# Leaving out the tiles that hold only padding, and joining two blocks, in a graph layer's edge phase

**Profiler page.** How to read it: one execution, slowest core, us unless ns; L and a number is a source line. 1 busy time by engine, 2 the same in 40 slices (tenths; PEclk the granted TensorE clock), 3 DMA queues, 4 the chain that set the end, 5 groups by cost and what they waited for, 6 DMA issues and landing times. The chain is left out here.

```text
span 2114.4 us, 52302 instructions
## 1 busy us (share of the span) xinstructions
PE 1836.5 (87%) x18546; PEld 1019.2 (48%) x18546; DVE 1491.8 (71%) x3645; ACT 536.5 (25%) x1056; POOL 1494.4 (71%) x1577
## 2 busy tenths in 40 slices
PE   5988898888888888888889999999999999999945
PEld 5444444444444444444445555455555555555533
DVE  4567666666666666666667777777777777777748
ACT  2222222222222222222222222222222222222227
POOL 2777777777777777777777777777777777777700
PEclk8899999999999999999999999999999999999975
DMA  8343333333333334334333433433343333333313
GB/s 299 108 115 113 114 114 113 114 113 114 112 114 113 114 114 113 114 113 114 114 113 114 116 114 113 114 114 114 112 115 114 113 114 114 114 114 113 111 16 124
DMA packets 161824, 245.13 MB, mean 116 GB/s; under 512 B 85360, under 2 KB 104944, under 8 KB 161776
## 3 DMA queue, kind: packets, MB, share of 16 engines
q0 software_dynamic: 75264, 205.62, 33.2%
q1 hardware_dynamic: 79904, 32.36, 5.8%
q10 hardware_dynamic: 6608, 6.55, 0.9%
HBM read 231.29 MB, written 13.11 MB: 116 GB/s over the span
## 5 line engine op out<-in xcount | busy, mean ns | idle before, releaser
L449 POOL DMA_INDIRECT near_X<-up_rows,idx x1568 | 1482.7, 946 | 518.6 <-issue 515.5
L637 DVE TENSOR_TENSOR near_prod<-near_tpw_ps,near_X 128x384 f32<-128x384 f32 x1568 | 794.0, 548 | 0.0
L633 DVE TENSOR_TENSOR near_prod<-near_tpw_ps,near_X 128x256 f32<-128x256 f32 x784 | 327.8, 418 | 530.5 <-DMA near_X<-up_rows,idx 515.2
L573 ACT ACTIVATE near_hid<-near_hid_ps 128x512 f32<-128x512 f32 x588 | 351.1, 597 | 1085.4 <-PE near_hid_ps L475 572.7
L488 PE MATMUL near_tpw_ps<-table,near_hid 64*128 64x256 f32 x3136 | 451.9, 407 | 0.0
L506 PE MATMUL near_sum_ps<-near_prod,near_hot 128*24 128x256 f32 x3136 | 250.6, 391 | 203.8 <-DVE sums L647 203.8
L488 PEld LDWEIGHTS near_tpw_ps<-table,near_hid 64*128 64x128 f32 x3136 | 274.7, 189 | 195.6 <-issue 153.7
L509 PE MATMUL near_sum_ps<-near_prod,near_hot 128*24 128x128 f32 x9408 | 339.3, 277 | 0.0
L509 PEld LDWEIGHTS near_sum_ps<-near_prod,near_hot 128*24 128x24 f32 x9408 | 278.5, 105 | 69.1 <-issue 2.4
L506 PEld LDWEIGHTS near_sum_ps<-near_prod,near_hot 128*24 128x24 f32 x3136 | 61.0, 101 | 422.2 <-issue 400.4
L475 PE MATMUL near_hid_ps<-near_hid,table 128*128 128x512 f32 x392 | 234.4, 682 | 1.4 <-ACT near_hid L573 1.4
(11 more groups left out here) (128 smaller groups left out, 693.7 us busy)
## 6 DMA issues: line engine op xcount, KB each, us to landing
near_X<-up_rows,idx POOLq DMA_INDIRECT x1568
rbf<-rbf_in_dram SPq DMA_DIRECT2D x196, 64.0 KB
x<-x_cm_dram SPq DMA_DIRECT2D x12, 512.0 KB, 11.0
up_rows<-up_sb ACTq DMA_DIRECT2D x12, 512.0 KB, 4.9
out_dram<-fin_y SPq DMA_DIRECT2D x12, 512.0 KB, 2.9
idx<-src_idx_dram SPq DMA_DIRECT2D x196, 4.0 KB
sh<-sh_in_dram SPq DMA_DIRECT2D x196, 16.0 KB
table<-table_dram SPq DMA_DIRECT2D x1, 998.0 KB, 9.7
```

Source lines behind the costliest of these rows:

```text
L449: pool.indirect_dma_start(out=X[u][:, t, :], out_offset=None, in_=up_dram[:, :], in_offset=bass.IndirectOffsetOnAxis(ap=idx[u][:, t:t + 1] ...
L573: nc.scalar.activation(out[:, :], hid_ps[:, :], ACT.Silu).then_inc((act1, act2, act3)[layer], 1)
L633: nc.vector.tensor_tensor(prod[u % 2][:, t, 0::7, :], tpw_ps[b][:, :, 0::3, :], X[u][:, t, 0:C].unsqueeze(2).to_broadcast([P, 2, 2, C]), A ...
L637: done = nc.vector.tensor_tensor(prod[u % 2][:, t, 1 + 3 * n:4 + 3 * n, :], tpw_ps[b][:, :, 1 + n:2 + n, :].to_broadcast([P, 2, 3, C]), x1 ...
```

**Starting point.**

| what | before |
|---|---|
| time, median of 3 runs | 2121.63 us |
| lowest and highest | 2115.21 and 2122.09 us |
| the profiled execution's own time | 2116.3 us |
| its span | 2114.4 us |
| mean granted clock of TensorE, share of full | 0.961 |
| PE / DVE / ACT / POOL busy | 87% / 71% / 25% / 71% |

**Computes.**

```python
up0 = h0 @ W_up0
up1 = jnp.einsum('ncx,cd->ndx', h1, W_up1)
r = jax.nn.silu(edge_rbf @ M1)          # 200000 x 16 -> 200000 x 64
r = jax.nn.silu(r @ M2)
r = jax.nn.silu(r @ M3)
tpw = (r @ M4).reshape(-1, 4, C)
snd, rcv = (edge_index[0], edge_index[1])
x0 = up0[snd]
x1 = up1[snd]
sh0 = edge_sh[:, 0]
sh1 = edge_sh[:, 1:]
m0e = tpw[:, 0] * x0 * sh0[:, None] + tpw[:, 3] * jnp.einsum('ecx,ex->ec', x1, sh1) * inv3
m1e = tpw[:, 1][:, :, None] * x0[:, :, None] * sh1[:, None, :] + tpw[:, 2][:, :, None] * x1 * sh0[:, None, None]
msg0 = jax.ops.segment_sum(m0e, rcv, num_segments=n)
msg1 = jax.ops.segment_sum(m1e, rcv, num_segments=n)
...
o0 = B0 @ WB0 + sc0                      # per node: W_lin, a polynomial, WB, and a skip product
o1 = jnp.einsum('ncx,cd->ndx', B1, WB1) + sc1
...
n0 = xc * jax.lax.rsqrt(var + eps) * gamma0 + beta0       # norm over all nodes
n1 = o1 * (jax.lax.rsqrt(nrm1 + eps) * gamma1)[None, :, None]
...
x = _layernorm(x + layer(...), axis=-1)
```

**Modification.** The number of tiles that hold an edge, 1,563, is known when the kernel is built. In the last group only 3 tiles are gathered and multiplied; a bank with one such tile is multiplied for that one alone, and a bank with none gets one strip matmul (`start` and `stop` together; its one-hot matrix is zero there) so that its strip is written. In the groups before nothing is left out. `finish` adds its work to the block of the edge phase, so that no block ends between them; VectorE waits for the last node sums and squares instead. Each engine loads `misfit` once, and its three branches compare the same register. The hunks that are left out replace `with chosen(engine)` by `with path.fast(engine)` in `edges_near` and by `with path.general(engine)` in `edges_any` and `collect`.

```diff
--- before.py
+++ after.py
@@ -47,6 +47,7 @@
         self.groups = SLOTS * (-(-edges // (GE * SLOTS)))
         self.edge_tiles = self.groups * TG
         self.padded_edges = self.groups * GE
+        self.full_tiles = -(-edges // P)
         self.dump = self.rows
         self.sum_rows = self.rows + P
 
@@ -63,6 +64,25 @@
 def strip_of(bank):
 
     return STRIP * (first_tile(bank) // 2)
+
+
+class Path:
+
+
+    def __init__(self, misfit):
+        self.misfit = misfit
+        self.counts = {}
+
+    def count(self, engine):
+        if engine not in self.counts:
+            self.counts[engine] = engine.value_load(self.misfit[0:1, 0:1], min_val=0, max_val=P)
+        return self.counts[engine]
+
+    def fast(self, engine):
+        return engine.If(self.count(engine) < 1)
+
+    def general(self, engine):
+        return engine.If(self.count(engine) > 0)
 
 
 def at_least(engine, semaphore, value):
...
@@ -363,20 +383,29 @@
                 nc.tensor.matmul(count_ps[:, :], ones[:, :], far[:, 0:1], start=True, stop=True).then_inc(counted, 1)
 
         with nc.Block() as block:
+            path = Path(misfit)
             node = NodeWork(nc, top, sz, x, sums, parts)
-            edges_near(nc, block, sz, up_dram, load_edges, idx, sh, rbf, loaded, parts, lane_row, rel, strip_at, base_i,
-                       misfit, sums, node)
-            edges_any(nc, block, sz, up_dram, sums_dram, dst_pt, dst_rows, load_edges, idx, sh, rbf, loaded, parts,
-                      lane_col, base_i, misfit, sums)
-            collect(nc, block, sz, sums_dram, identity, misfit, sums, node)
-
-        finish(nc, sz, x, sums, out, identity, fold_halves, parts, eps_col, node)
-
-
-def edges_near(nc, block, sz, up_dram, load_edges, idx, sh, rbf, loaded, parts, lane_row, rel, strip_at, base_i,
-               misfit, sums, node):
+            edges_near(nc, block, path, sz, up_dram, load_edges, idx, sh, rbf, loaded, parts, lane_row, rel, strip_at,
+                       base_i, sums, node)
+            edges_any(nc, block, path, sz, up_dram, sums_dram, dst_pt, dst_rows, load_edges, idx, sh, rbf, loaded,
+                      parts, lane_col, base_i, sums)
+            collect(nc, block, path, sz, sums_dram, identity, sums, node)
+            finish(nc, block, sz, x, sums, out, identity, fold_halves, parts, eps_col, node)
+
+
+def edges_near(nc, block, path, sz, up_dram, load_edges, idx, sh, rbf, loaded, parts, lane_row, rel, strip_at, base_i,
+               sums, node):
 
     G = sz.groups
+
+    def full(g):
+
+        return min(TG, max(0, sz.full_tiles - g * TG)) if isinstance(g, int) else TG
+
+    def tiles_of(g, b):
+
+        return min(2, max(0, full(g) - first_tile(b)))
+
     w_m1, w_m2, w_m3, w_m4 = parts["w_m1"], parts["w_m2"], parts["w_m3"], parts["w_m4"]
     with ExitStack() as ctx:
         def sb(name, shape, dt=F32):
@@ -421,10 +450,6 @@
 
         n_in = 3
 
-        def chosen(engine):
-            count = engine.value_load(misfit[0:1, 0:1], min_val=0, max_val=P)
-            return engine.If(count < 1)
-
         @block.sync
         def _(sp):
             def step(i, u, k):
@@ -434,7 +459,7 @@
                 at_least(sp, prod_done, BANKS * (g - SLOTS + 1))
                 load_edges(sp, g, u)
 
-            with chosen(sp):
+            with path.fast(sp):
                 run_steps(sp, step, sz, 0)
                 sp.wait_ge(added, G)
 
...
@@ -445,13 +470,13 @@
                 pool.wait_ge(loaded[u], 16 * n_in * (i + 1))
                 at_least(pool, prod_done, BANKS * (g - SLOTS + 1))
                 clear(pool, gathers_cleared)
-                for t in range(TG):
+                for t in range(full(g)):
                     pool.indirect_dma_start(
                         out=X[u][:, t, :], out_offset=None, in_=up_dram[:, :],
                         in_offset=bass.IndirectOffsetOnAxis(ap=idx[u][:, t:t + 1], axis=0),
                     ).then_inc(gathered[u], 16)
 
-            with chosen(pool):
+            with path.fast(pool):
                 run_steps(pool, step, sz, 0)
 
         @block.tensor
...
@@ -495,20 +520,23 @@
 
                 if k == 0:
                     pe.wait_ge(hot_done, g + 1)
-                    pe.wait_ge(prod_done, BANKS * (g + 1))
+                    pe.wait_ge(prod_done, BANKS * g + sum(tiles_of(g, b) > 0 for b in range(BANKS)))
                     at_least(pe, strips_out, g)
                     at_least(pe, added, g)
                 for c in range(4):
                     for b in range(BANKS):
+
+                        if k >= tiles_of(g, b) and (k > 0 or c > 0):
+                            continue
                         t = first_tile(b) + k
                         rows = slice(strip_of(b), strip_of(b) + NEAR)
                         if c == 0:
                             done = nc.tensor.matmul(strip_ps[rows, :, :], hot[u % 2][:, t, 0, :],
-                                                    prod[u % 2][:, t, 0:4, :], start=k == 0, stop=False)
+                                                    prod[u % 2][:, t, 0:4, :], start=k == 0, stop=tiles_of(g, b) == 0)
                         else:
                             done = nc.tensor.matmul(strip_ps[rows, 0:c + 1:c, :], hot[u % 2][:, t, c, :],
                                                     prod[u % 2][:, t, 3 + c:8:4 - c, :], start=False,
-                                                    stop=k == 1 and c == 3)
+                                                    stop=k == tiles_of(g, b) - 1 and c == 3)
                 if k == 1:
                     done.then_inc(summed, 1)
 
...
@@ -550,7 +578,7 @@
                 if k is not None and u == SLOTS - 1:
                     node.back(pe, k, 0, tile_ps)
 
-            with chosen(pe):
+            with path.fast(pe):
                 layer1(0, 0)
                 layer2(0, 0)
                 layer3(0, 0)
...
@@ -625,17 +653,20 @@
                                         ALU.is_equal).then_inc(shift_done, 1)
 
             def products(g, i, u, b):
-                t = slice(first_tile(b), first_tile(b) + 2)
+                n = tiles_of(g, b)
+                if n == 0:
+                    return
+                t = slice(first_tile(b), first_tile(b) + n)
                 if b == 0:
-                    dve.wait_ge(gathered[u], 16 * TG * (i + 1))
+                    dve.wait_ge(gathered[u], 16 * (TG * i + full(g)))
                     at_least(dve, summed, g - 1)
                 dve.wait_ge(mm4, BANKS * g + b + 1)
-                nc.vector.tensor_tensor(prod[u % 2][:, t, 0::7, :], tpw_ps[b][:, :, 0::3, :],
-                                        X[u][:, t, 0:C].unsqueeze(2).to_broadcast([P, 2, 2, C]), ALU.mult)
+                nc.vector.tensor_tensor(prod[u % 2][:, t, 0::7, :], tpw_ps[b][:, 0:n, 0::3, :],
+                                        X[u][:, t, 0:C].unsqueeze(2).to_broadcast([P, n, 2, C]), ALU.mult)
                 x1 = X[u][:, t, C:F].rearrange("p t (k c) -> p t k c", k=3)
-                for n in range(2):
-                    done = nc.vector.tensor_tensor(prod[u % 2][:, t, 1 + 3 * n:4 + 3 * n, :],
-                                                   tpw_ps[b][:, :, 1 + n:2 + n, :].to_broadcast([P, 2, 3, C]),
+                for v in range(2):
+                    done = nc.vector.tensor_tensor(prod[u % 2][:, t, 1 + 3 * v:4 + 3 * v, :],
+                                                   tpw_ps[b][:, 0:n, 1 + v:2 + v, :].to_broadcast([P, n, 3, C]),
                                                    x1, ALU.mult)
                 done.then_inc(prod_done, 1)
 
...
@@ -753,11 +784,6 @@
 
         n_in = 3
 
-        def chosen(engine):
-
-            count = engine.value_load(misfit[0:1, 0:1], min_val=0, max_val=P)
-            return engine.If(count > 0)
-
         @block.sync
         def _(sp):
             def step(i, u):
...
@@ -1281,7 +1302,7 @@
                                      ALU.add).then_inc(self.o_summed, 1)
 
 
-def finish(nc, sz, x, sums, out, identity, fold_halves, parts, eps_col, node):
+def finish(nc, block, sz, x, sums, out, identity, fold_halves, parts, eps_col, node):
 
     Q = 2
     batches = [range(t, min(t + Q, sz.tiles)) for t in range(0, sz.tiles, Q)]
@@ -1333,8 +1354,6 @@
             cols = slice(h * C, (h + 1) * C)
             return ((row[:, 0:C], bank[:, 0, cols]),
                     (row[:, C:F].rearrange("p (c k) -> p k c", k=3), bank[:, 1:4, cols]))
-
-        block = ctx.enter_context(nc.Block())
 
         @block.sync
         def _(sp):
...
@@ -1401,6 +1420,8 @@
         @block.vector
         def _(dve):
             nodes = float(sz.nodes)
+            dve.wait_ge(node.o_summed, sz.tiles)
+            dve.wait_ge(node.o_squared, sz.tiles)
             nc.vector.tensor_reduce(total[:, 0:1], node.o0_sums[:, :], AX.X, ALU.add).then_inc(total0, 1)
             nc.vector.tensor_reduce(total[:, 3:4], node.o1_squares[:, :], AX.X, ALU.add)
```

(20 more changed lines are left out.)

**After the run.** Change in run time: -0.22%.

| what | before | after |
|---|---|---|
| time, median of 12 runs each on one chip | 2121.77 us | 2116.47 us |
| the profiled execution's own span | 2114.4 us | 2108.7 us |
| mean granted clock of TensorE | 0.961 | 0.961 |
| tiles gathered | 1,568 | 1,563 |

The ratio is 0.9978 with a 95% interval of 0.9968 to 0.9987: 4.7 us faster on about 2,120, between 2.8 and 6.8 us (the two medians lie 5.3 us apart). That is faster beyond the noise, by about 0.2%.

A forecast was written before the change was run, and what follows sets the result against it. GpSimd's gathers were taken to pace the edge phase. The last group's 2.5 + 2.2 = 4.7 us plus 3.8 us before the last stage gave 8.5 us, so 2121.6 - 8.5 = 2113.1 us; predicted 2113.0, range 2105 to 2119 us.

The forecast's parts named there:

- faster by over 0.3%: Whole kernel: outcome faster, given chance 0.66, against same (within 0.3%) 0.31 and slower 0.03.
- The pace of the gathers stays: Edge phase, all groups but the last: GpSimd still issues one gather per 1.25 us, with the same waits.
- Of the 6.2 us that GpSimd saves only part arrives, as TensorE is behind too: Last group: GpSimd ends 6.2 us sooner, but strip matmuls start near 2021.4 instead of 2023.90, 2.5 us sooner.
- 14 of 32 strip matmuls would save 18/32 of 3.9 us, 2.2 us: Last group on TensorE: 14 strip matmuls instead of 32, which took 2023.90 to 2027.81, save 2.2 us.
- Half of the 7.32 us between node work and last stage goes, 3.8 us: ScalarE's idle time before the last stage: loads and barrier go, jumps stay; half, 3.8 us, taken as an estimate.
- The last stage keeps its time: Last stage, after the edge phase and node work: its own work stays as it is, no gain counted.
- The way to the other side, in which VectorE, TensorE and ScalarE pay for cold code one after the other: Last stage's start without barrier: two 7.3 us gaps instead of one, 2124 or 2129 us; slower overall had chance 0.03.

**Why the prediction was right in its direction, and too high in two of its terms.**

The change makes the kernel 5.3 us faster by its medians (2121.77 to 2116.47 us) and 4.7 us by the ratio (0.9978, interval 0.9968 to 0.9987). The main cause is that the last group's rows no longer land late: with only the five padding gathers left out of the kernel before, and all multiplications kept, it took 2113.03 us against 2118.57 (ratio 0.9975, interval 0.9965 to 0.9985), and in one execution of each the stretch from the node sum of the third last group to the copy of the last group's strips fell from 14.66 to 11.02 us; the whole change has 10.96 there. With nothing left out, and random rows in place of the one row that the padding repeats, a trace has 11.10. The forecast was 8.5 us less and 2113.0 us in all, 2105 to 2119; the time is in that range, but the gain was put too high, and "faster by over 0.3%" was held the likeliest, where 0.2% came.

- **The pace of the gathers stays.** Right. From the first gather to the third last group's node sum before and after take 1959.40 and 1959.49 us, and a gather 1.25 us in both.
- **Of the 6.2 us that GpSimd saves only part arrives, as TensorE is behind too.** Right: it was to let the last strip matmuls start 2.5 us sooner, and they start 2.16 us sooner from that same node sum (10.75 to 8.59 us). In the last group VectorE now waits for TensorE's weights, 2.25 us, and no longer for a gather. But the reason that VectorE had waited until 2018.21 us was only half seen. The padding's gathers did not only take GpSimd's time: the padding repeats one sender, so 704 of the group's 1,024 reads went to one row of device memory. DMA engines were busy 93% of the time at 84 GB/s there,

```profile
2014.00:2016.00 2.00, 0.00 (x0) 0.59 0.93 84
```

  where the columns are the window, its length, GpSimd's busy time, TensorE's granted clock, the DMA engines' share and GB/s; in the edge phase's loop the share is 0.39 to 0.40 at 113 to 114 GB/s. With random rows in the padding, and nothing left out, the data were there 2.3 us after the last gather instead of 4.4, and in that trace the group took 11.10 us. Its timed gain, 1.7 us with an interval from a gain of 3.8 to a loss of 0.2, leaves open how much of the effect every run has.
- **14 of 32 strip matmuls would save 18/32 of 3.9 us, 2.2 us.** This step failed. The stretch from the first of these matmuls to the copy of their strips does fall, from 3.91 to 2.37 us, but not for the count: with all 32 kept and only the gathers left out it takes 2.43 us. The matmuls of the four strips write different partitions and run beside each other: at full clock six instructions on each of four strips take 0.86 us together, on each of two strips 0.85, and on one strip alone 0.82. What sets the time in these rows is the longest strip, and one strip kept both of its tiles. The Trainium skill, page "TensorE: Matmul & The Clock Gate", section "Part 3: Packing small matmuls — row/col tiling", says that matmuls at different tile positions run concurrently in the array; these 0.85 and 0.86 us agree. The 1.5 us came from TensorE's clock. Before, it had idled 2.78 us ahead of these matmuls and they ran at a granted clock that fell to 0.50, the lower of the two levels (1.2 of 2.4 GHz):

```profile
2022.00:2024.00 2.00, 0.10 (x4) 1.00 0.00 0
2024.00:2026.00 2.00, 2.00 (x40) 0.65 0.00 0
2026.00:2028.00 2.00, 1.77 (x31) 0.50 0.00 0
```

  After, it had idled 0.62 us, and ran them at full clock:

```profile
2020.00:2022.00 2.00, 1.38 (x18) 1.00 0.00 0
2022.00:2024.00 2.00, 1.69 (x20) 1.00 0.00 0
```

  (the columns as above, with TensorE's busy time and its instructions). With random rows in the padding it had idled 0.97 us and ran all 32 in 2.43 us at full clock:

```profile
2020.00:2022.00 2.00, 1.93 (x56) 1.00 0.00 0
```

  And in the changed kernel too the clock fell, earlier, behind an idle time of TensorE of 2.33 us that ended at 2013.24:

```profile
2014.00:2016.00 2.00, 2.00 (x26) 0.52 0.05 12
```

  So both shares of the last group's 3.70 us have one cause: rows that land in time let the matmuls start 2.16 us sooner, and the shorter idle time ahead of them keeps the clock, 1.54 us, of which 0.06 goes with the lower count.
- **Half of the 7.32 us between node work and last stage goes, 3.8 us.** This step failed too, as a term sized with no row: 1.2 us went (8.72 to 7.54 us between ScalarE's last squares of the nodes and its first of the last stage). With the barrier put back alone it is 8.40 us, so the barrier with its jump is 0.86 us; two loads of the count make about 0.3, no more than four executions with them differ among themselves. That the jumps over the general path stay was right, but they are nearly all of the stretch: the changed kernel without the second of the two functions jumped over has 3.66 us there, and without both 1.42, with 10, 5 and 0 instruction packets fetched. The Trainium skill, page "Runtime: NRT & Kernel Launch", section "Instruction fetch mechanics", says that a taken branch whose target isn't in the window already fetched forces a DMA fetch before execution goes on; the three packet counts agree. In time, taking out the second function gave 3.88 us here, and the first after it 2.24.
- **Only ScalarE's gap was read, and that was part of the error.** VectorE's was as wide, 7.51 us against 7.32. ScalarE's own idle time did fall by 2.66 us (7.32 to 4.66), but its squares in the last stage need the mean that VectorE and TensorE make, and VectorE still idles 6.57 us.
- **The last stage keeps its time.** Right: 60.74 us before and 60.70 after.
- **The way to the other side, in which VectorE, TensorE and ScalarE pay for cold code one after the other.** It was to bring 2124 us or more, and didn't happen: the engines make their jumps side by side. TensorE goes on 0.23 us after VectorE's first work there (2047.12 after 2046.89) and ScalarE had its table loaded by then.

That the node work between took 17.13 us before and 16.73 after is not put down to the change. The same work took from 16.10 to 17.89 us in eight executions; in the two with 17.88 and 17.89 TensorE's granted clock was 0.50 from 2032 us on, and before and after the change it was full until 2036. The clock doesn't explain all of that spread: with only the five gathers left out it was 0.50 to 0.54 from 2032 to 2038 us, and this work took 16.78 us.

**What to carry to other kernels.**

Padding that repeats one index can cost more than its count: its reads all go to one row, and in the trace here they landed late. Leave it out of the gathers first, as the matmuls that go with it may run in the shadow of others. Count what a group of matmuls on separate partitions takes by its longest chain, not by their number. Code that isn't run is not free where it lies on the way: before cutting loads or barriers in a gap between stages, take the skipped code out once as a test, since here 6.1 of 7.5 us went with it.

**What the runs showed of the hardware that was not expected.**

- Gathers of 128 rows that name one row of device memory: 0.42 us per packet against 0.15 with random rows, and 4.4 us from the last gather's end to the first use of its data instead of 2.3, in one execution of each.
- 24 strip matmul instructions on four strips take 0.86 us, 12 on two strips 0.85, 6 on one strip 0.82, all at full clock.
- Two jumps over skipped functions cost 6.1 us together. Taking out the second (some 250 instructions of VectorE in the code) gave 3.88 us, and the first (some 350) after it 2.24, so the time doesn't go by the amount of code alone. Why is open; the order and the place of the functions weren't varied.
- The load of a count from SBUF to a register, twice on each engine, cost about 0.3 us beside those jumps, no more than executions of one kind differ.
